# Half-row tiles for two early FFN1 tiles, a fifth copied tile and a new order of VectorE's work in a fused attention and FFN kernel

## The diff under test

The first two FFN1 tiles of a chunk are computed together. Behind the first pair half of the rows of tile 0 and the other half of tile 1 are multiplied, behind the next pair the other halves, each pass as two matmuls of 64 rows into the two banks. Sequence 0's first chunk keeps the full-row tiles. VectorE copies five tiles instead of four, into six buffers instead of four, and copies the first two only behind the second half. V's block has 17 columns instead of 32. On VectorE the statistics of the layer norm go from p = 2 to 1, the fp16 pairs from p = 10 to 9, and the addition to W1 from p = 9 to 12.

```diff
+VC = HD + 1
 BEHIND = {
-    0: [("ffn1", 0, 0, 1)],
-    1: [("ffn1", 0, 1, 2)],
+    0: [("early", 0, 0, 1)],
+    1: [("early", 0, 1, 2)],
     2: [("ffn1", 0, 2, MT)],
...
-    9: [("ffn1", 1, 0, 1)],
-    10: [("ffn1", 1, 1, 2)],
+    9: [("early", 1, 0, 1)],
+    10: [("early", 1, 1, 2)],
...
-LN_STATS, LN_RSTD, LN_APPLY, TURN_XN, SPLIT_PAIR, ADD_B2 = 2, 3, (3, 4), (4, 6), (10, 10), (7, 7)
-SCALE_ODD, ADD_M1, SPLIT_XT, SPLIT_M1, ADD_M2, COPY_V, SPLIT_M2 = 9, 9, 11, 13, 15, 16, (17, 0)
+LN_STATS, LN_RSTD, LN_APPLY, TURN_XN, SPLIT_PAIR, ADD_B2 = 1, 3, (3, 4), (4, 6), (9, 9), (7, 7)
+SCALE_ODD, ADD_M1, SPLIT_XT, SPLIT_M1, ADD_M2, COPY_V, SPLIT_M2 = 9, 12, 11, 13, 15, 16, (17, 0)
...
-EARLY = (4, 4)
-GELUS = 4
+EARLY = (5, 5)
+GELUS = 6
...
-        v_ones = sb("v_ones", [P, NT, HEADS, VW])
+        v_ones = sb("v_ones", [P, NT, HEADS, VC])
...
-                        last = pe.matmul(o_ps[VW * j:VW * (j + 1), half, q0 % BANK:q0 % BANK + n],
+                        last = pe.matmul(o_ps[VW * j:VW * j + VC, half, q0 % BANK:q0 % BANK + n],
...
+            def early(b, c, half):
+                tok = slice(CHUNK * c, CHUNK * (c + 1))
+                if half == 0:
+                    if c == 0:
+                        pe.wait_ge(w1_ready, b)
+                        pe.wait_ge(xt_split, b)
+                    for m in range(2):
+                        bank_for("ffn1", b, c, m)
+                passes = [(w, xx, t) for t in range(DT) for w, xx in ((w1_hi, xt_hi), (w1_hi, xt_lo), (w1_lo, xt_hi))]
+                for n, (w, xx, t) in enumerate(passes):
+                    for h in (1, 0) if half else (0, 1):
+                        m = h ^ half
+                        rows = slice(HROWS * h, HROWS * (h + 1))
+                        last = pe.matmul(work[:, m, :], w[rows, t, P * m:P * (m + 1)], xx[rows, t, tok],
+                                         start=(half, n) == (0, 0), stop=(half, n) == (1, len(passes) - 1), skip_group_check=True)
+                        if (half, n) == (1, len(passes) - 1):
+                            last.then_inc(work_ready, 1)
...
+                        elif what == "early" and arg[2] == 2:
+                            copy_early(b, arg[0], 0, 2)
```

More of the change, by code:

```diff
@@ L164, in _uses @@
                         had[m % 2] += 1
+                elif what == "early":
+                    if until == 2:
+                        for m in range(2):
+                            end["ffn1", b, c, m] = m, had[m], len(end)
+                            had[m] += 1
                 elif until == FFN2_PASSES:
@@ L434, in _ @@
             pool.memset(ident, 0.0).then_inc(ident_zero, 1)
-            pool.memset(v_ones[:, :, :, HD:HD + 1], 1.0)
-            pool.memset(v_ones[:, :, :, HD + 1:VW], 0.0).then_inc(v_ones_made, 1)
+            pool.memset(v_ones[:, :, :, HD:VC], 1.0).then_inc(v_ones_made, 1)
             pool.wait_ge(ident_zero, 1)
@@ L678, in _ @@
                             ffn1(b, *arg)
+                        elif what == "early":
+                            early(b, *arg[:2])
                         else:
```

## What the kernel has to compute

```python
x  = L0_attn_x                                   # (8, 1024, 256)
xn = layernorm(x)
# causal attention with q = k = v = xn, 16 heads
w    = softmax(where(causal, q @ k.T / sqrt(16), min))
attn = w @ v
# FFN whose weights get a product of tokens 1..16 added, for each sequence
lt = xn[:, 1:17]; even = lt[:, ::2]; odd = lt[:, 1::2]
m1 = (even[:, :4, :, None] * odd[:, :4, None, :]).reshape(8, 1024, 256)
m2 = (even[:, 4:, :, None] * odd[:, 4:, None, :]).reshape(8, 256, 1024)
h   = gelu(xn @ W1.T + scale * (xn @ m1.T) + b1)
ffn = h @ W2.T + scale * (h @ m2.T) + b2
out = x + attn + ffn
```

## Baseline

| what | value |
|---|---|
| time, median of 3 runs | 858.03 us (858.02 to 858.69) |
| the profiled execution's own time, its span | 858.2 us, 856.5 us |
| TensorE matmuls, busy | 807.8 us, 94% of the span |
| ScalarE, busy | 688.5 us, 80% |
| VectorE, busy | 661.8 us, 77% |
| GpSimd, busy | 266.1 us, 31% |
| chain that ended last | TensorE 63%, ScalarE 17%, VectorE 14% |

### Its profile

How to read it: one execution, slowest core, us unless ns; L and a number is a source line. 1 busy time by engine, 2 the same in 40 slices (tenths; PEclk the granted TensorE clock), 3 DMA queues, 4 the chain that set the end, 5 groups by cost and what they waited for, 6 DMA issues and landing times.

```text
span 856.5 us, 17751 instructions
## 1 busy us (share of the span) xinstructions
PE 807.8 (94%) x6952; PEld 426.9 (50%) x6952; DVE 661.8 (77%) x1364; ACT 688.5 (80%) x748; POOL 266.1 (31%) x533
## 2 busy tenths in 40 slices
PE   3898999999999999999999999999999999999996
PEld 2534545545455454554545554455555455554553
DVE  6997887969868798787887788786986969873353
ACT  3787888888888888888878888888888888888884
POOL 3224233232432324233241333323243232422321
PEclk9999999999999999999999999999999999999999
DMA  6987846666658755596646875666756775612202
GB/s 222 192 178 156 227 112 166 106 165 193 153 132 153 156 178 131 135 195 136 202 111 145 167 201 136 164 103 160 210 126 160 108 186 164 161 25 50 63 1 38
DMA packets 248306, 123.41 MB, mean 144 GB/s; under 512 B 198376, under 2 KB 215328, under 8 KB 247328
## 3 DMA queue, kind: packets, MB, share of 16 engines
q1 hardware_dynamic: 245744, 121.07, 59.8%
q10 hardware_dynamic: 2480, 1.22, 0.5%
HBM read 81.30 MB, written 40.95 MB: 143 GB/s over the span
## 4 chain that ended last, share of the span: by engine, by line
PE 63%; ACT 17%; DVE 14%; issue 4%; POOL 1%; DMA 0%; DVEq 0%
PE o_ps L579 23%; PE work L622 15%; PE scores L559 13%; PE work L600 11%; ACT probs L472 10%; DVE w L779 3%; ACT L472 2%; ACT gelu L492 2%; ACT gelu L487 2%; POOL probs L464 1%; DVE xt_pair L740 1%; ACT L487 1%; DVE xt_pair L741 1%; DVE gelu L844 1%; DVE o_sb L819 1%
## 5 line engine op out<-in xcount | busy, mean ns | idle before, releaser
L472 ACT ACTIVATE probs<-scores 128x1024 f32<-128x1024 f32 x576 | 555.0, 1024 | 107.7 <-PE scores L559 105.7
L464 POOL TENSOR_SCALAR_AFFINE_SELECT probs<-probs 128x256 f32<-128x256 f32 x512 | 258.9, 527 | 569.6 <-ACT probs L472 567.9
L579 PE MATMUL o_ps<-probs,v_ones 128*32 128x512 f32 (+3 forms) x3072 | 279.3, 490 | 2.5 <-DVE o_sb L819 1.6
L559 PE MATMUL scores<-q_stack,k_stack 64*128 64x512 f16 (+3 forms) x1536 | 186.5, 328 | 10.3 <-ACT probs L472 9.9
L579 PEld LDWEIGHTS o_ps<-probs,v_ones 128*32 128x32 f32 x3072 | 83.2, 109 | 133.3 <-issue 118.0
L559 PEld LDWEIGHTS scores<-q_stack,k_stack 64*128 64x128 f16 x1536 | 55.3, 94 | 173.1 <-ACT probs L472 123.2
L600 PE MATMUL work<-xt_hi,w_hi 128*128 128x512 f32 x256 | 107.1, 418 | 15.3 <-DVE gelu L844 10.0
L819 DVE STREAM_TRANSPOSE o_sb<-o_ps 128x512 f32<-128x512 f32 x64 | 45.8, 716 | 93.3 <-PE o_ps L579 93.0
L622 PE MATMUL work<-g_hi,w_hi 64*128 64x512 f32 x512 | 109.7, 423 | 0.0
L622 PE MATMUL work<-g_hi,w_lo 64*128 64x512 f32 x512 | 106.7, 412 | 0.0
L622 PE MATMUL work<-g_lo,w_hi 64*128 64x512 f32 x512 | 105.0, 405 | 0.0
(11 more groups left out here) (70 smaller groups left out, 612.5 us busy)
## 6 DMA issues: line engine op xcount, KB each, us to landing
q_dram<-xt_pair SPq DMA_DIRECT2D x31, 512.0 KB, 5.1
q_stack<-q_dram SPq DMA_DIRECT2D x62, 256.0 KB, 4.1
k_stack<-k_dram SPq DMA_DIRECT2D x124, 128.0 KB, 4.1
w<-w1t SPq DMA_DIRECT2D x8, 1024.0 KB, 8.1
xt_w<-w2t SPq DMA_DIRECT2D x8, 1024.0 KB, 6.7
k_dram<-xt_pair SPq DMA_DIRECT2D x16, 512.0 KB, 3.2
acc<-x SPq DMA_DIRECT2D x32, 256.0 KB, 6.3
out<-acc SPq DMA_DIRECT2D x126, 64.0 KB, 2.4
```

Source lines behind the costliest of these rows:

```text
L464: pool.affine_select(out=blk, in_=blk, compare_op=ALU.is_ge, fill=0.0, base=0, pattern=[[0, 2], [1, P]], channel_multiplier=-1).then_inc(m ...
L472: act.activation(probs[:, slot % RING, 2 * half:2 * half + 2, :].rearrange("p h q -> p (h q)"), scores[:, half, :], ACT.Exp, scale=EXP_SCA ...
L559: last = pe.matmul(scores[:, half, h * BANK + at:h * BANK + at + n], k_stack[rows, g % 2, half, kb * P:(kb + 1) * P], q_stack[rows, g % 2, ...
L579: last = pe.matmul(o_ps[VW * j:VW * (j + 1), half, q0 % BANK:q0 % BANK + n], v_ones[:, kb, heads_of(g).start + 2 * j, :], probs[:, slot % ...
```

## On the chip

New time over old: 1.017, so slower.

The changed kernel takes 872.03 us (median of 4 runs, 871.79 to 875.58) against 858.02 us: a ratio of 1.017, 95% interval 1.015 to 1.019. It is slower by 14.0 us, where 11 us less were forecast. The profiled execution is the slowest of the four, 875.58 us with a span of 873.8 us, so the two profiled executions differ by 17.4 us.

The account below looks back on a forecast made before the run. TensorE was taken to bound the kernel, busy 807.8 of 856.5 us. The bursts' 10 us (14.7 - 4.8) and 1 us from the 64-row blocks gave 847 us (858 - 11), range 841 to 854.

Parts of the forecast that it names:

- after the burst: Second chunk's FFN1 burst: the W1 addition (3.25 us), behind which the copies came late, was to follow the burst.
- The strongest way to a slower kernel: FFN1 bursts: statistics and pairs delay copies 0.3 us beyond the old waits in each of 16, 863 us; slower 0.04.
- The bursts were to gain 10 us: 16 FFN1 bursts: waits of 14.7 us for VectorE's copies and a GELU shrink, less 4.8 us left, 10 us gained.
- residual wait of 0.3 us in each burst: 16 FFN1 bursts: the last tile waits for ScalarE's sixth GELU and statistics precede the first burst's copies; 4.8 us left.
- the 14.7 us of waits: First pass of an FFN1 tile, 16 bursts: 10.0 us waiting for VectorE's copy, 4.7 us for a GELU out of PSUM.
- The half-row tiles were to bring 1 us in 30 blocks: 64-row FFN1 tiles: rounds take 4.61 us either way, as scores wait for ScalarE's exponentials; 1 us counted.
- For V's 17 columns nothing was counted: V's block: the shorter weight loads run behind matmuls, so no gain was counted.

## Afterwards

### Why the prediction was wrong

**What was measured, and the main cause.** The change made the kernel slower by 14.0 us (872.03 against 858.02 us) because VectorE comes too late to empty the PSUM bank of the attention output at p = 14, in seven of eight sequences. These pairs grew by 26.1 us between the two profiled executions: 2.6 us of wait in each sequence and, in six of the seven, about 1.2 us more because TensorE's granted clock fell to 0.50. Two parts of the change make VectorE late together. The W1 addition was moved from p = 9 to p = 12, ahead of the transpose by which VectorE empties that bank; it took 3.83 us there, and 3.6 us were to spare. The fifth copied tile then holds back VectorE's splits of the GELU tiles until FFN1's fifth tile has left TensorE: they begin 1.3 us later, the split of x behind them takes 0.6 us more, and TensorE, freed from its burst waits, comes 0.7 us sooner. With the addition and the fp16 pairs put back, and everything else as changed, the kernel took 846.50 us. With the fifth copy taken out of the second chunk, 853.56 us. With the addition moved alone in the kernel before, 854.67 us. The pairs' earlier place is no part of it: the kernel with four copies keeps it and loses 0.2 to 0.3 us at p = 14, and in the changed kernel VectorE waits for TensorE three times within that burst (1.17, 0.69 and 0.67 us in sequence 3), so what stood ahead of the burst is made good.

**The step that failed.** The forecast let the addition come "after the burst" and counted nothing for it there. It looked at what the addition delays at p = 9 to 11 and not at what stands behind it at p = 12 and 13. The rows of the kernel before would have told: VectorE ended the transpose at 420.55 for a bank that was wanted at 424.19, and an addition of 3.25 us was to go in front of it, with a fifth copy ahead of both. The strongest way to a slower kernel was sought in the copies of the bursts, where nothing was lost in sequences 1 to 7, and not at p = 14.

**It isn't the place but the work.** With the addition behind that transpose the 26.1 us at p = 14 vanish, but 21.1 us come back at p = 0 of the next sequences, and the kernel takes 866.88 us. In the kernel before VectorE still waits 2.81 us for TensorE at p = 15 (sequence 3); with the addition behind the transpose it has no wait left from the second chunk's burst to the end of the sequence, so a delay isn't made good. It comes out at the next bank that TensorE wants and finds full. The first block of half-row tiles seems to make that worse, as it wants both FFN banks at once, and in that kernel the first was empty 1.5 us before the second; no run has the late addition and five copies with full-row tiles. With the wait at p = 14 in place the wait at p = 0 isn't seen, since TensorE is late itself.

**What VectorE's order means.** The product that fills the bank began at 428.54, but the transpose began at 435.97, with the end of the addition: VectorE takes its instructions in the order of the program. The Trainium skill says so on the page "TensorE: Matmul & The Clock Gate", section "Architectural detail: the array is 16× 32×32, not 1× 128×128", which has VectorE's queue as strictly first in, first out. By that rule, the trace agrees: counted from the start of the pair at p = 11, the transpose began at 24.91 us with the addition ahead of it and at 21.07 us with the addition behind it.

**The clock.** In the changed kernel TensorE stood still for 2.64 us at p = 14 of sequence 3 and then worked at a granted clock of 0.50 (1.2 GHz) from 436.90 to 439.50; eight matmuls took 1.91 us. In sequence 1 it stood still for 2.55 us, the clock stayed at 1.00 in that stretch, and the eight took 1.05 us; there the pair grew by 2.7 us instead of 3.8 to 4.0 us. The length of the wait does not decide it: in sequence 2 a wait of 2.45 us was followed by the fall, and at p = 5 of sequence 0 one of 3.06 us was not. The Trainium skill, page "TensorE: Matmul & The Clock Gate", section "What's actually happening", has a gate that lets the clock fall to half when the engine has been idle; the rows agree with the two levels, and show that a wait of one length may or may not bring it. The forecast had no term for it: some 1.2 us in each of six sequences. The other three executions of the changed kernel were 3.5 to 3.8 us shorter than the profiled one, with a mean granted clock of 0.984 to 0.989 instead of 0.982, which would fit fewer such falls; they were not traced.

**What was right.** The bursts were to gain 10 us, and the changed kernel gained 5.3 us in the first chunk's and 8.1 us in the second chunk's (sequences 1 to 7). The forecast had left a residual wait of 0.3 us in each burst; nearly nothing is left there. Of the 14.7 us of waits that it counted on, 2.4 us stood in the very first burst, and they are still there. The second chunk's gain hardly needed the addition's new place: with the addition and the pairs back at their old places it was still 6.8 of 8.1 us. The half-row tiles were to bring 1 us in 30 blocks, since the scores behind them wait for ScalarE. Alone in the kernel before, they left the pairs 0, 1, 9 and 10 as long as they were; the kernel took 855.04 us all the same, 4.0 us less than the kernel before beside it, as VectorE no longer waits for tile 0 at p = 9 and comes earlier to the copies of the second burst. For V's 17 columns nothing was counted. Pairs where nothing else differs are 0.01 to 0.03 us shorter in all kernels with 17 columns, about 1 us in all; no run has them alone.

**A smaller loss** of 5.9 us stands in sequence 0. At p = 11 (3.0 us) the fp16 pairs, now at p = 9, have waited 4.75 us for their transposed x to be loaded, so the copies come late, TensorE waits 2.38 us and then meets the halved clock. The pairs' place alone doesn't make this: with the pairs back at p = 10 the loss was gone, but so it was in three kernels that keep them at p = 9, where the wait for the load was 2.6 to 2.9 us. Why the load came later in the profiled execution of the change is open. At p = 0 (1.5 us) the wait of 2.4 us in the very first burst is the same as before, but this time the clock fell. At p = 5 (1.5 us) TensorE waits 3.06 us for a bank of the attention output, where it waited 1.55 us before.

**VectorE beside GpSimd.** The split of x takes 1.84 + 3.12 us in the changed kernel and 1.43 + 2.91 us before, 0.6 us more, also where the addition is back at p = 9 but not with four copies. The traces show where this comes from: the later work falls beside GpSimd's masks. Of the addition's 56 instructions in the changed kernel the 30 that began while a mask ran took 0.62 us each and the 26 others 0.47 us; in the kernel before none began beside a mask, and all took 0.48 us. So it is with the 28 casts of the split: the 14 that took 0.62 to 0.63 us all began beside a mask, and of the 14 others, at 0.41 to 0.42 us, one did, at the mask's very start. This is also why the addition, 3.25 us at its old place, took 3.83 us at the new one. That the masks are the cause is read from the traces; no run moves them.

### What to carry to other kernels

To move work on a busy engine out of one stage's way is to put it in another's: before the move, list what stands behind it in that engine's order, when each of these is wanted, and how much there is to spare (here 3.6 us, for an addition of 3.8 us), and price the work at its new place, not its old one. Two changes that each fit into the same spare time, or nearly, don't fit together, and a faster consumer uses it up from the other side. If a delay disappears from one place only to come out at a later one, as here when the addition was put behind the transpose, the engine has too much work in that stretch; what helped here was work taken out of it (the addition, 846.50 us) or begun sooner (four copies, 853.56 us).

### What was not expected of the hardware

Waits of 2.2 to 3.1 us were followed by a fall of TensorE's clock in some cases and not in others, and the longer wait was not always the one. In the changed kernel 2.64 and 2.45 us were, 2.55 and 3.06 us were not. In the kernel with the addition behind the transpose three waits of 2.76 us at p = 0 were, and two of 2.76 and 2.77 us at the same place were not; six passes behind one of 2.76 us followed each other every 0.43 us, and behind one of 2.19 us every 0.24 us. With the addition cut in two, seven waits of up to 1.8 us at p = 0, 12.7 us in all, left the clock alone. So the price of a wait of about 2.5 us was 2.7 or about 3.9 us in the same kernel.

An instruction of VectorE can take a third longer beside a mask of GpSimd: 0.62 instead of 0.47 us for each of the addition's instructions that began while a mask ran, with no exception among the 56 of the changed kernel.
